# Seven block products for eight in the expert matrices of a three-stage transformer kernel

### What does this kernel compute?

```python
x = x + attention(layernorm(x))
x = x + experts(layernorm(x))      # the part that changes, f32, 2048 tokens x 512
x = x + delta(layernorm(x))
x = x + experts(layernorm(x))      # the same weights again

# experts:
gate = xf @ Wg + bg                # router, softmax over the six best of eight
g = jnp.einsum('td,ndh->tnh', xf, Wgate) + bgate      # n = 6, h = 256
u = jnp.einsum('td,ndh->tnh', xf, Wup) + bup
h = jax.nn.silu(g) * u
eo = jnp.einsum('tnh,nhd->tnd', h, Wdown) + bdown
routed_out = jnp.einsum('tnd,tn->td', eo, w)
share = jax.nn.silu(xf @ Ws_up + bs_up) @ Ws_down + bs_down
```

### Which lines change?

The tokens are now taken in pairs of tiles. Each matrix (a shared half, a gate or an up matrix, 512 x 256) is seen as 2 x 2 blocks, and so is the pair of token tiles; the block product is made from seven block multiplications, each of two matmuls, in place of eight. VectorE makes four sums of weight blocks for each matrix, four sums of token blocks for each pair, and, for each matrix, five sums that join the products of three banks; ScalarE copies the first product out of its bank and takes the four silus of a shared or gate matrix. The hidden blocks of the second tile of a pair are kept, and their down products run after the pair's matrices. The down products of the first tile for group g-1 stand behind the matrices of group g, half behind its gate, half behind its up matrix. Weights come through rings of three matrices and four down blocks. In the delta stage, five short jobs move from "long", ahead of `solve_u`, to "inner", behind it.

```diff
--- before.py
+++ after.py
+SG = SC // 2
+GROUPS = SG + NR
+MATS = SG + 2 * NR
+WRING, DRING = 3, 4
 FT = 512
 FN = T // FT
+PAIRS = FN // 2
...
+def matrix(m):
+    p, i = divmod(m, MATS)
+    return (p, i, "S") if i < SG else (p, SG + (i - SG) // 2, "GU"[(i - SG) % 2])
+def ups_before(m):
+    return NR * (m // MATS) + max(m % MATS - SG, 0) // 2
+def silus_before(m):
+    return 4 * (m - ups_before(m))
+def down_index(p, side, g):
+    return (2 * p + side) * GROUPS + g
...
+        ts = sb("token_sums", [P, 3, 2, FT])
...
+                def multiply(m, bank, block, moving, fresh, last_of):
+                    for k in range(2):
+                        ins = pe.matmul(ps[:, bank, :], wm[:, m % WRING, block, k, :], moving[:, k, :],
+                                        start=(fresh and k == 0), stop=(last_of and k == 1), skip_group_check=True)
+                    ins.then_inc(product, 1)
+                def products(m):
+                    p, g, kind = matrix(m)
+                    first_of_pair = m % MATS == 0
+                    b11, b21 = xnt[:, 0:2, tokens(p, 0)], xnt[:, 2:4, tokens(p, 0)]
+                    t3, b22 = xnt[:, 0:2, tokens(p, 1)], xnt[:, 2:4, tokens(p, 1)]
+                    pe.wait_ge(wm_in[m % WRING], 16 * (m // WRING + 1))
+                    if m > 0:
+                        if matrix(m - 1)[2] == "U":
+                            pe.wait_ge(hidden, 4 * ups_before(m - 1) + 1)
+                        else:
+                            pe.wait_ge(silued, silus_before(m - 1) + 1)
+                    multiply(m, BA, 0, b11, True, False)
+                    if m > 0:
+                        pe.wait_ge(added, 5 * (m - 1) + 4)
+                    if first_of_pair:
+                        pe.wait_ge(tokens_summed, 4 * p + 2)
+                    pe.wait_ge(summed, 4 * m + 2)
+                    multiply(m, BB, 5, ts[:, 1], True, False)
+                    if m > 0:
+                        pe.wait_ge(added, 5 * (m - 1) + 5)
+                    multiply(m, BC, 4, ts[:, 0], True, False)
+                    if m == 0:
+                        turn_logits()
+                    if first_of_pair:
+                        pe.wait_ge(tokens_summed, 4 * p + 3)
+                    pe.wait_ge(summed, 4 * m + 3)
+                    pe.wait_ge(added, 5 * m + 1)
+                    multiply(m, BB, 2, t3, False, False)
+                    pe.wait_ge(copied, m + 1)
+                    multiply(m, BA, 1, b21, False, True)
+                    if first_of_pair:
+                        pe.wait_ge(tokens_summed, 4 * p + 4)
+                    pe.wait_ge(added, 5 * m + 2)
+                    multiply(m, BB, 3, ts[:, 2], False, True)
+                    pe.wait_ge(summed, 4 * m + 4)
+                    pe.wait_ge(added, 5 * m + 3)
+                    multiply(m, BC, 6, b22, False, True)
+                def down(p, side, g, chunks=tuple(range(HC))):
+                    q, last_mat = down_index(p, side, g), group_mats(p, g)[-1]
+                    if 0 in chunks:
+                        pe.wait_ge(wd_in[q % DRING], 16 * (q // DRING + 1))
+                    if g < SG:
+                        pe.wait_ge(silued, silus_before(last_mat) + 3 + side)
+                    else:
+                        pe.wait_ge(hidden, 4 * ups_before(last_mat) + 3 + side)
+                    if q == 0:
                         pe.wait_ge(logits_max, 1)
...
+                    for c in chunks:
+                        hid = (hid_a[:, g % 2, c], hid_b[:, g, c])[side]
+                        for i in range(4):
+                            if g == 0 and c == 0 and q > 0:
+                                pe.wait_ge(acc_read, 4 * (2 * p + side - 1) + i + 1)
+                            last = pe.matmul(ps[:, 4 + i, :], hid[:, i * P:(i + 1) * P], wd[:, q % DRING, c, :],
+                                             start=(g == 0 and c == 0), stop=False)
+                    if HC - 1 in chunks:
+                        last.then_inc(down_done, 1)
...
+                products(0)
+                for p in range(PAIRS):
+                    for g in range(1, GROUPS):
+                        mats = group_mats(p, g)
+                        for n, m in enumerate(mats):
+                            products(m)
+                            down(p, 0, g - 1, (n,) if len(mats) == HC else (0, 1))
+                        if p == 0 and g == 1:
+                            turn_weights()
+                    down(p, 0, GROUPS - 1)
+                    bias(2 * p)
+                    for g in range(GROUPS):
+                        down(p, 1, g)
+                        if g == 0 and p + 1 < PAIRS:
+                            products(MATS * (p + 1))
+                    bias(2 * p + 1)
...
+                for m in range(PAIRS * MATS):
+                    p, g, kind = matrix(m)
+                    act.wait_ge(product, 7 * m + 1)
+                    if m > 0:
+                        act.wait_ge(added, 5 * (m - 1) + 4)
+                    if kind == "U":
+                        c = HC * (g - SG)
+                        act.activation(first_a, ps[:, BA, :], ACT.Identity, bias=bu[:, c:c + 1])
+                        act.activation(first_b, ps[:, BA, :], ACT.Identity, bias=bu[:, c + 1:c + 2]).then_inc(copied, 1)
+                        continue
+                    act.activation(first_a, ps[:, BA, :], ACT.Copy).then_inc(copied, 1)
...
+                def weight_sums(m, n):
+                    if m == PAIRS * MATS:
+                        return
+                    a = lambda block: wm[:, m % WRING, block]
+                    if n == 0:
+                        dve.wait_ge(wm_in[m % WRING], 16 * (m // WRING + 1))
+                    else:
+                        dve.wait_ge(summed, 4 * m + n)
+                    to, one, other, op = ((4, 2, 3, ALU.add), (5, 4, 0, ALU.subtract), (2, 0, 2, ALU.subtract),
+                                          (6, 1, 5, ALU.subtract))[n]
+                    dve.tensor_tensor(a(to), a(one), a(other), op).then_inc(summed, 1)
+                def token_sums(p, n):
+                    b11, b21 = xnt[:, 0:2, tokens(p, 0)], xnt[:, 2:4, tokens(p, 0)]
+                    b12, b22 = xnt[:, 0:2, tokens(p, 1)], xnt[:, 2:4, tokens(p, 1)]
+                    if n == 0 and p > 0:
+                        dve.wait_ge(product, 7 * MATS * p)
+                    if n > 0:
+                        dve.wait_ge(tokens_summed, 4 * p + n)
+                    to, one, other = ((ts[:, 0], b12, b11), (ts[:, 1], b22, ts[:, 0]), (b12, b22, b12),
+                                      (ts[:, 2], b21, ts[:, 1]))[n]
+                    dve.tensor_tensor(to, one, other, ALU.subtract).then_inc(tokens_summed, 1)
...
+                def weigh(m, c, side):
+                    n = ups_before(m)
+                    if (c, side) == (0, 0):
+                        dve.wait_ge(wb_in[n % 2], 16 * (n // 2 + 1))
+                        dve.wait_ge(silued, silus_before(m))
+                    dve.tensor_tensor(act_g[:, c, side], act_g[:, c, side], wb[:, n % 2, side], ALU.mult).then_inc(weighed, 1)
+                def join(m, n):
+                    p, g, kind = matrix(m)
+                    out_a, out_b = (act_g[:, :, 0], act_g[:, :, 1]) if kind == "G" else (hid_a[:, g % 2], hid_b[:, g])
+                    first = first_b if kind == "U" else first_a
+                    dve.wait_ge(product, 7 * m + (2, 4, 4, 6, 7)[n])
+                    if n == 0:
+                        dve.wait_ge(copied, m + 1)
+                    if n == 2:
+                        dve.wait_ge(added, 5 * m + 2)
+                        if kind == "G":
+                            dve.wait_ge(hidden, 4 * ups_before(m))
+                        elif p > 0:
+                            dve.wait_ge(down_done, down_index(p - 1, 1, g) + 1)
+                    if n == 3 and kind != "G" and (p > 0 or g >= 2):
+                        before = down_index(p, 0, g - 2) if g >= 2 else down_index(p - 1, 0, GROUPS - 2 + g)
+                        dve.wait_ge(down_done, before + 1)
+                    to, one, bank = ((two, first_a, BB), (three, first, BB), (out_b[:, 1], three, BC), (out_a[:, 1], first, BB),
+                                     (out_b[:, 0], two, BC))[n]
+                    dve.tensor_tensor(to, one, ps[:, bank, :], ALU.add).then_inc(added, 1)
+                def hide(m, c, side):
+                    p, g, kind = matrix(m)
+                    if (c, side) == (0, 0):
+                        dve.wait_ge(product, 7 * m + 5)
+                        dve.wait_ge(weighed, 4 * ups_before(m) + 1)
+                        if p > 0 or g >= 2:
+                            before = down_index(p, 0, g - 2) if g >= 2 else down_index(p - 1, 0, GROUPS - 2 + g)
+                            dve.wait_ge(down_done, before + 1)
+                        b = bu[:, HC * (g - SG):HC * (g - SG) + 1]
```

(234 more changed lines are left out.)

83 lines of the change are left out of this document (15 added, 68 removed).

### What does the profiler show before the change?

How to read it: one execution, slowest core, us unless ns; L and a number is a source line. 1 busy time by engine, 2 the same in 40 slices (tenths; PEclk the granted TensorE clock), 3 DMA queues, 4 the chain that set the end, 5 groups by cost and what they waited for, 6 DMA issues and landing times. The chain is left out here.

```text
span 3580.5 us, 85211 instructions
## 1 busy us (share of the span) xinstructions
PE 3398.0 (95%) x37232; PEld 1633.0 (46%) x37232; DVE 1885.3 (53%) x3186; ACT 1435.6 (40%) x3321; POOL 125.2 (3%) x457
## 2 busy tenths in 40 slices
PE   7989999996889999999999999999999869999999
PEld 4444444443445444444545454444545434444444
DVE  2321111114787778778877978787888431111111
ACT  2020000003457656766675576567666531000000
POOL 0000000000000000000000000000000000000000
PEclk9999999998989999999999999999999969999999
DMA  4030010004101111121111211111211033000000
GB/s 167 0 99 0 30 30 0 12 0 155 35 29 32 51 54 38 38 67 43 41 52 38 64 35 49 41 38 40 67 40 35 14 133 99 29 1 30 0 12 12
DMA packets 84626, 156.70 MB, mean 44 GB/s; under 512 B 8872, under 2 KB 34856, under 8 KB 80416
## 3 DMA queue, kind: packets, MB, share of 16 engines
q1 hardware_dynamic: 84256, 151.25, 13.1%
HBM read 134.19 MB, written 17.04 MB: 42 GB/s over the span
## 5 line engine op out<-in xcount | busy, mean ns | idle before, releaser
L1384 PE MATMUL psum<-dl_xt,dl_wqkv 128*128 128x512 f32 x1536 | 778.9, 625 | 9.5 <-DVE dl_qkv L1026 9.5
L554 DVE SCALAR_TENSOR_TENSOR f_act_g<-psum,f_bup,f_act_g 128x512 f32<-128x512 f32 x96 | 72.1, 751 | 910.2 <-ACT f_act_g L508 910.2
L1026 DVE SCALAR_TENSOR_TENSOR dl_qkv<-psum,dl_par,dl_qkv 128x511 f32<-128x511 f32 (+2 forms) x576 | 428.6, 744 | 33.4 <-ACT dl_tails L873 26.3
L508 ACT ACTIVATE f_act_g<-psum,f_bgate 128x512 f32<-128x512 f32 x96 | 66.0, 687 | 923.1 <-PE psum L444 923.1
L1384 PEld LDWEIGHTS psum<-dl_xt,dl_wqkv 128*128 128x128 f32 x1536 | 258.2, 190 | 250.3 <-issue 215.1
L444 PE MATMUL psum<-xnt_sb,wup 128*128 128x512 f32 x768 | 345.2, 592 | 0.0
L440 PE MATMUL psum<-xnt_sb,wgate 128*128 128x512 f32 x768 | 345.2, 592 | 0.0
L462 PE MATMUL psum<-f_wdown,f_hidden 128*128 128x512 f32 x768 | 344.9, 592 | 0.0
L1391 PE MATMUL psum<-dl_wo,dl_sg 128*128 128x512 f32 x512 | 260.8, 623 | 1.4 <-issue 1.1
L869 ACT ACTIVATE dl_qkv<-psum,dl_par 128x512 f32<-128x512 f32 x192 | 148.9, 776 | 219.3 <-PE psum L1384 219.2
L444 PEld LDWEIGHTS psum<-xnt_sb,wup 128*128 128x128 f32 x768 | 145.9, 190 | 183.7 <-issue 183.7
(11 more groups left out here) (200 smaller groups left out, 4453.3 us busy)
## 6 DMA issues: line engine op xcount, KB each, us to landing
dl_wqkv<-in_dw_qkv SPq DMA_DIRECT2D x192, 256.0 KB, 2.6
dl_wo<-in_dwo SPq DMA_DIRECT2D x16, 1024.0 KB, 5.2
f_weights_b<-f_weights_by_expert SPq DMA_DIRECT2D x48, 256.0 KB, 6.4
wgate<-in_wgate SPq DMA_DIRECT2D x2, 3072.0 KB, 18.7
wup<-in_wup SPq DMA_DIRECT2D x2, 3072.0 KB, 24.4
f_wdown<-in_wdown SPq DMA_DIRECT2D x2, 3072.0 KB, 11.8
x_sb<-in_x SPq DMA_DIRECT2D x4, 1024.0 KB, 9.1
x_after_experts<-x_sb SPq DMA_DIRECT2D x16, 256.0 KB, 2.2
```

The lines of the kernel that those rows point to most:

```text
L1026: tap_ = lambda dl: dve.scalar_tensor_tensor(y_[:, dl:TT], ps[:, bank, 0:TT - dl], par[:, h, 4 * a + 3 - dl:4 * a + 4 - dl], y_[:, dl:TT], ...
L1384: last = pe.matmul(ps[:, bank, :], wq[:, n % RING, m, :], xt[:, u // HG % 2, m, :], start=(m == 0), stop=(m == KC - 1))
```

### What were the times without the change?

| | |
|---|---|
| median of three runs | 3580.24 us (3578.93 to 3582.58) |
| the profiled execution, its own time | 3582.45 us |
| its span in the trace | 3580.5 us, mean granted clock 0.976 |
| PE busy | 3398.0 us (95%) |
| DVE busy | 1885.3 us (53%) |
| ACT busy | 1435.6 us (40%) |
| matmul rows of L444, L440, L462 (experts) | 768 each, 345.2, 345.2 and 344.9 us |
| moved by DMA | 156.70 MB |

### Did it help?

New time over old: 0.9722, so faster.

The changed kernel takes 3481.9 us (median of four runs, 3476.66 to 3484.42) against 3580.77 us, a ratio of 0.9722 with a 95% interval of 0.9705 to 0.9739. That is about 99 us less. Its profiled execution has a span of 3479.9 us at a mean granted clock of 0.974 against 0.976 before, so the clock hardly changed; the spans differ by 100.6 us.

A forecast was written before the change was run, and what follows sets the result against it. TensorE was taken to bound both expert stages. From 3580.2 us, 96.2 came off for 56 fewer products a stage, about 3 was added for stalls, and the short jobs counted 0: 3487 us, range 3470 to 3510.

The forecast's parts named there:

- the main term: Both expert stages: 56 fewer TensorE products a stage at 0.859 us, 48.1 us a stage, 96.2 us for both.
- stalls of the expert stages: Start of a stage and change of pair: 1 to 3 us a stage allowed, about 3 us in the sum.
- the moved short jobs: Delta stage: TensorE's work is kept, its waits of 24.5 and 17.5 us may shift; 0, give or take 8 us.
- VectorE fits: Expert stages: a gate and up pair costs VectorE 15.9 us, while TensorE needs 30.9 us for it.
- The tightest handshakes: Expert stages: block six's wait (about 0.8 us, covered by 1.72) and the next gate's second block's (3.6, covered by 5.1).
- The strongest rival: Handshakes between blocks idle TensorE 2 us or more in each of 56 matrices, 112 us against 96: 3596 us; slower 0.03.

### Why was the prediction right?

The forecast was 3487 us, from a sum of three terms; 3481.9 was measured. The direction and the main term held. Two smaller terms were off in opposite directions: stalls of the expert stages, put at 3 us, came to 6.4, and the moved short jobs, put at 0, gave 10.7. That the total came within 5.1 us is in part luck, as the first miss hid a third of the second.

**The main cause: TensorE makes 56 f32 products of 128x512 fewer in each expert stage, and the stages are bound by TensorE throughout.** The sum put 0.859 us on each, 48.1 us a stage and 96.2 in all; the rows it quoted, 3.43 us for four products, give 0.858, a difference of 0.1 us in all. The stages became 44.4 and 45.5 us shorter in the trace (614.46 to 570.09, 615.05 to 569.59). With one block product of each matrix made twice, so eight again, and everything else of the change kept, the kernel took 3572.59 us in place of 3481.9 and its stages 616.50 and 615.78 us: the gain of the expert stages is gone. The kernel before with nothing but the short jobs moved took 3572.72 us, 0.13 us apart, so these times leave nothing of the gain of the expert stages to smaller weight loads or the new order.

**VectorE fits, as said.** A gate and up pair was put at 15.9 us of VectorE work by 0.69 us for 128x512 and an estimate of 0.43 us for 128x256. It is busy for 14.97 us in the 30.90 of a pair, with 26 instructions (the stretch of one pair, columns as above), and the weight sums took 0.424 us:

```profile
253.67:284.57 30.90, 30.90 (x74) 13.68 (x72) 14.97 (x26) 4.60 (x7) 0.00 (x0) 1.00 0.32 99
```

The weight sums by their source line, with shortest, median and longest duration in ns:

```profile
L637 DVE TENSOR_TENSOR wmats<-wmats x224: 416/424/427, 198.2 to 3386.4; 128x256 f32<-128x256 f32 x112
```

The Trainium skill, page "VectorE: DVE Perf Modes", section "The TRN2 errata — SBUF-src ops pay a fixed extra latency per instruction", gives an f32 tensor_tensor add of N elements as (N+151)/0.96 ns, checked there at 512 and 2048. By that formula 424 ns is an estimate for 256; the trace agrees, with a median of 424.

**The tightest handshakes had the slack that was counted.** The forecast was that the next gate's second product waits for two weight sums about 3.6 us behind the up matrix, while four down products and one block cover 5.1. With all eight down products behind the gate, only 1.72 us covered them, and TensorE waited 1.88 us in each of 20 places; the kernel took 3536.57 us. The placement, half behind each matrix, is worth 54.7 us against all behind the gate, more than half of what the seven products bring. In that kernel's trace the two stages are 57.3 us longer: 42.4 for the 20 waits, 9.8 for four more of 2.20 us for the last hidden block of a pair, and 5.1 for matmul rows at the lower clock behind three of those four. All down products behind the up matrix was not tried.

**Mis-sized: the stalls at the start of a stage and at the change of tile.** The prediction allowed 1 to 3 us a stage, 3 in the sum. The stages fell short of 48.1 us by 3.7 and 2.6 us, 6.4 together. The rows show 5.6 us of waits of TensorE: 1.1 for joins beside the router's work, 1.1 for a join behind the sums and norm statistics of a finished tile, which VectorE takes at the start of the first stage's second pair, and 3.4 for VectorE to read the accumulators before the second tile's down products may overwrite them, four times up to 0.9 us. A stall costs 0.24 us more than its row shows, which makes these seven 7.3 us; the kernel before had two of 0.16 us, 0.8 by the same count. The difference, 6.5, accounts for the 6.4 that were missing. In the version with eight products the waits for joins vanished and the last kind stayed.

**Failed: "the reordered short jobs, 0, give or take 8".** The stretch between the expert stages became 10.7 us shorter in the trace, outside the 8 that were allowed. With the jobs put back in the changed kernel the time was 3490.58 us and the stretch 2144.55; with the jobs moved alone in the kernel before it was 3572.72 us (ratio 0.9978, 0.9968 to 0.9987) and 2133.00. In medians that is 8.7 us against the changed kernel and 6.5 against the kernel before. TensorE's busy time in the stretch stayed (1999.74 and 1999.90 us), so idle time went, most of it waits in the recurrent chain. The wait for the new state fell from 11.8 us in 20 times to 7.5 in 9, and that for `dl_rbuf`, the vector that the solve starts from, from 24.5 to 21.3: 7.5 us of the 10.7. Both came back with the jobs (11.9 and 25.7). The other 3 us are spread over smaller waits and were not traced. The rows of before that the prediction quoted were the waits ahead of the solve and of the state step; the wait for the state, 16.4 us with both of its buffers, stood in the same list and was left out of it. Read from the code, not shown by a run of its own: a job that moves from ahead of the solve to behind it starts the solve, and the chain behind it, sooner; and where such a job stands between solve and state step, the third quarter of a long product moves behind the state step, where it covers the wait for the state.

**The strongest rival did not happen.** Idle gaps of 2 us in each of 56 matrices would have given 3596 us. In the steady state there are none: 18 products take 15.45 us, 0.858 each.

### What carries over to other kernels?

Where TensorE is the limit for whole stages and VectorE is idle there, a scheme that trades products for sums can pay nearly the full price of the products (89.8 of 96.2 us here), if each sum has a piece of other TensorE work in front of its reader. Count that cover for each handshake (what the reader waits for, how many operations stand ahead of it in VectorE's order, what TensorE does meanwhile), and spread filler work so that the longest chain has the most: the same work with all filler in the other place lost 54.7 us here. In a chain that crosses engines, moving independent work from ahead of a link to behind it can pay by itself, so look at all waits of the chain, not only at the two beside the moved piece.

### What was not expected of the hardware?

A wait of TensorE can cost clock as well. With all eight down products of a group behind its gate matrix, TensorE waited 2.20 us for VectorE at four places. Behind three of them the granted clock was lower for a while (0.50, which is 1.2 GHz, from 436.60 to 440.00 us, behind the first), four matmul rows started 0.86 us apart in place of 0.43, and 1.7 us were lost each time. Behind the fourth, after the same wait, the clock stayed at 1.00. Behind none of that kernel's 20 waits of 1.88 us did a group lose time in this way.

A stall costs more than the idle time that its row shows, here 2.12 us for 1.88. Of the 0.24 us, 0.17 come from how the profile is read: the shown end of a group of matmul rows lies 0.17 us behind the start of a group that follows without a wait (3.60 us shown, 3.43 from start to start).

An f32 product of 128x512 costs 0.858 us at granted clock 1.00, which is 2.4 GHz. The Trainium skill, page "FP8 and Floating Point Precision", section "TensorE Precision Notes", has true FP32 take four passes through the array; four passes of 512 columns, if one column takes one cycle, would be an estimate of 0.853 us, and by that rule the trace agrees within 0.005.
